# One run of steps over the second node pass and the mixed stage, with one output bank for the last three node chunks

## The chip, the cores and the metric

The kernel runs on one core of a Trainium2 chip. TensorE (PE in the profile), VectorE (DVE), ScalarE (ACT), GpSimd (POOL) and the queue of SyncE (SP) run side by side and meet at semaphores only. The metric is the device time of one launch in microseconds.

## The reference, cut to what matters

Two graph layers over 100,000 nodes of 64 values and 25,000 edges, each ahead of it a layer norm and a ReLU:

```python
h = jnp.maximum(_layernorm(x), 0.0)
x = x + L0(h, ...)    # messages of the edges, softmax over each node's edges, sum agg;
                      # h1 = (agg + h) @ W1, batch norm over all nodes, relu(h1) @ W2
h = jnp.maximum(_layernorm(x), 0.0)
x = x + relu(concatenate([h, neigh / count]) @ W + b)   # neigh: sum of h[src] over the edges of a node
```

Only nodes that are the destination of an edge have a non-zero `agg` or `neigh`. The kernel therefore does the second half of the work twice: once for every node as if it had no edge (the second node pass), and once more for the sources and destinations of the edges, whose results then overwrite the rows of the destination nodes (the mixed stage).

## The kernel before, in words

**Stages.** The first stages compute layer norms, messages and the batch-norm sums. The last two stages, with which this change deals, are:

- The second node pass (`run(e, NODES, second, lag=2, lead=1, unroll=4)` on TensorE, ScalarE and VectorE, L924, L1118, L1551): 49 chunks (`BC`) of 16 tiles of 128 rows, called N0 to N48 here.
- The mixed stage (`run(e, SECONDS, second, lag=2, lead=1, unroll=8)`, L929, L1121, L1554): 28 chunks of 14 tiles, called S0 to S27. Even ones hold sources of edges, odd ones destinations.

**A step.** `run` calls `second(at)` once for each chunk and, with `lag=2`, twice more to drain. In one call three chunks are in work: `now` goes through the two products of the first layer (`hidden_product` L809, `hidden` L1067, `first_product` L852, and the residual sum `first_residual` L1467), `ago` through the layer norm (`centre2` L1472 and L1475, `square2` L1086, `square_sum2` L1481, `root2` L1090, `norm2` L1485 and L1492), and `old` through the second layer (`turn_h1` L865, `copy_h1` L1074, `out_product` L881, `final` L1500). Every chunk is treated in two parts, u=0 and u=1. So each step of an engine is one fixed row of instructions, and the engines follow each other through semaphores.

**What the mixed stage has besides.** A source chunk first gets its aggregate added to its h (`add_agg`, L1445), from loads of `h_src` and `agg_src`. Every chunk of the mixed stage is then transposed by TensorE one step ahead of its own (`turn_h`, L795) and copied by ScalarE (`copy_h`, L1060). The turned sources are summed by a scan (L1507), and the destinations use those sums (L1524, L879).

**The banks.** The node pass puts the two parts of its output into two PSUM banks, `ps_o` and `ps_t[1]` (`o_bank`, L362). Each is opened with the bias (`set_bias`, L1080). The mixed stage needs `ps_t[1]` for `turn_h`, so there both parts of the output go through `ps_o`, one after the other: part 1 is opened only when VectorE has read part 0.

**The seam.** Between the two runs TensorE waits for all of `x1_done` and `fin_done` of the nodes (L925, L926), and the first source chunk is added, turned and copied on its own (L1553, L928, L1120), with nothing beside it. The mixed stage then fills up anew.

**The loads.** SyncE's program is a run of its own, `node2_io` (L669). It loads `h` and `x` of a node chunk four chunks ahead (L606, L607) and stores the results of the chunk four steps back (L637, L635). At its step 49 it issues the loads of S0 and S1 (`load2`, L640: L648, L652, L656, L661), after the last node results those of S2 and so on. GpSimd gathers `agg_src` during the node pass (L412), waits for all node stores and then scatters the finished destination rows into the output (L455), 14 transfers for each destination chunk.

Of the kernel before, what the change touches and what calls it, by code (L numbers as in the profile page):

```python
# [74 lines left out]

def run(e, part, step, lag=0, lead=0, unroll=2):

    first = 4 if unroll == 4 else 2 + (lag + 1) // 2 * 2
    rounds = max(0, (part.n - lead - first) // unroll)

    def alone(c):
        def at(d):
            if not 0 <= c + d < part.n:
                return None
            return Chunk(part, unroll, 0, c + d)
# [17 lines left out]
def build(nc, x, src, dst, edge_attr, w_edge, w1, gamma, beta, w2, w_out, b_out, out):  # L103
# [7 lines left out]
    BC = -(-N // BROWS)  # L111
# [11 lines left out]
    W = EJ * P  # L123
# [23 lines left out]
    with ExitStack() as ctx:  # L147
# [210 lines left out]
        def w_bank(ch, u):  # L358

            return ps_w  # L360

        def o_bank(ch, u):  # L362
            return ps_t[1] if ch.part is NODES and u == 1 else ps_o

# [99 lines left out]
        def _(e):  # L464
# [174 lines left out]

            def load2(ch):  # L640

                first = ch.part is SECONDS and early(ch)
# [16 lines left out]
                if not first:  # L659
                    e.wait_ge(x1_done, (ch.c + BC) * 2 - 2)  # L660
                e.dma_start(xb[ch.s][:, 0:W], pair_chunk(x_src if src_side else x_dst, ch)).then_inc(x2_in[ch.s], 16)  # L661

# [6 lines left out]
            def node2_io(at):  # L669
                if at(0) and at(-4):  # L670
                    load2_node(at(0), rows_of(at))
                if at(-3) and at(-4) is None:
                    keep_counts()
                if at(-1) and at(0) is None:
                    for s in range(2):
                        e.wait_ge(h_out[s], 16 * EC)
                        e.wait_ge(v_used[s], EC // 2)
                    e.wait_ge(inv_put, 32)
                    for c in range(2):
                        load2(Chunk(SECONDS, 2, 0, c))  # L680
                if at(-4):
                    store2_node(at(-4), last=at(-3) is None)

            run(e, NODES, node2_io, lag=4, lead=1, unroll=4)

            def edge2_io(at):
                if not early(at(0)):
                    load2(at(0))
# [5 lines left out]
        def _(e):  # L694
# [91 lines left out]
            def turn_h(ch, u):  # L786
# [4 lines left out]
                else:  # L791
                    e.wait_ge(h2_in[ch.s], (ch.w + 1) * 16)
                wait_past(e, t_copied, ch.c * 2 + u)
                for j in range(j0, j0 + n):
                    mm = e.transpose(ps_t[1][:, (j - j0) * P:(j - j0 + 1) * P],  # L795
                                     hin[ch.s][:, j * P:(j + 1) * P], ident[:, :])
# [95 lines left out]
            def second(at):  # L892


                now, ago, old, soon = at(0), at(-1), at(-2), at(1)
                ahead = now and soon and now.part is not NODES
                if now and not (now.part is NODES and ago is None):
# [25 lines left out]

            run(e, NODES, second, lag=2, lead=1, unroll=4)  # L924
            e.wait_ge(x1_done, 2 * BC)  # L925
            e.wait_ge(fin_done, 2 * BC)  # L926
            for u in range(2):
                turn_h(Chunk(SECONDS, 8, 0, 0), u)  # L928
            run(e, SECONDS, second, lag=2, lead=1, unroll=8)  # L929


        @block.scalar
        def _(e):
# [142 lines left out]
            def set_bias(ch, u):  # L1076

                n = quads(ch)[u][1]
                wait_past(e, fin_done, outs(ch) * 2 + (u - 1 if ch.part is NODES else u))
                e.activation(o_bank(ch, u)[:, 0:n * P], bias_sb[:, 0:n * P], ACT.Copy).then_inc(bias_set, 1)  # L1080
# [12 lines left out]
            def second(at):  # L1093
                now, ago, old, soon = at(0), at(-1), at(-2), at(1)
                ahead = now and soon and now.part is not NODES
                if now:
                    hidden(now, 0)
                if old and not is_source(old):
                    set_bias(old, 0)
                    if old.part is NODES:  # L1100
                        set_bias(old, 1)
                    copy_h1(old, 0)
                    copy_h1(old, 1)
# [4 lines left out]
                if ago:  # L1108
                    square2(ago)
                if old and is_dest(old):  # L1110
                    set_bias(old, 1)
# [4 lines left out]

            e.wait_ge(o_opened, 1)
            run(e, NODES, second, lag=2, lead=1, unroll=4)  # L1118
            for u in range(2):
                copy_h(Chunk(SECONDS, 8, 0, 0), u)  # L1120
            run(e, SECONDS, second, lag=2, lead=1, unroll=8)  # L1121


        @block.vector
        def _(e):
# [400 lines left out]
            def second(at):  # L1526
# [7 lines left out]
                if old and is_source(old):  # L1534
                    neighbours(old, first=at(-3) is None)
                    if now is None:
# [13 lines left out]

            run(e, NODES, second, lag=2, lead=1, unroll=4)  # L1551

            add_agg(Chunk(SECONDS, 8, 0, 0))  # L1553
            run(e, SECONDS, second, lag=2, lead=1, unroll=8)  # L1554

# [20 lines left out]
```

## Time and profile before

| | us |
|---|---|
| Median of 3 runs | 1403.85 (1398.94 to 1407.41) |
| Profiled execution, its own time | 1394.16 |
| Span of the profiled execution | 1392.4 |
| VectorE busy | 1144.0 (82%) |
| TensorE busy, matmuls | 981.5 (70%) |
| GpSimd busy | 992.3 (71%) |
| ScalarE busy | 858.9 (62%) |

The page's slices are 34.8 us each. The second node pass ends in the 31st slice, where the mixed stage begins. In rows of the time line the first number is the start of a group of like instructions, in us from the start of the span, the second how long the group took, and the bracket at the end says how long the engine sat idle before and what released it.

### The profile page before, as it was taken

To read this page: it belongs to the slowest core of one execution; us is meant where nothing else is said; L and a number is where in the kernel's file an instruction comes from. 1 tells how busy PE (TensorE), PEld (TensorE's weight loads), DVE (VectorE), ACT (ScalarE), POOL (GpSimd) and SP (SyncE) were. 2 spreads that over 40 slices of the span, in tenths; PEclk is the share of its full clock that TensorE was granted. 3 is DMA by queue.
4 is the path that set the end of the run, shared out by engine and by line. 5 is a ranking of instruction groups with operands and counts; after the bars stand their busy time and mean duration, and the time that the engine had idled before them with its cause. 6 is when DMAs were issued, how large, how long until landed. Compare 5 with 4: busy or idle time off the path is not lost. (4 is left out here: it accounts for less than half of the span.)

```text
span 1392.4 us, 23066 instructions
## 1 busy us (share of the span) xinstructions
PE 981.5 (70%) x6779; PEld 797.5 (57%) x6779; DVE 1144.0 (82%) x1292; ACT 858.9 (62%) x2161; POOL 992.3 (71%) x1052
## 2 busy tenths in 40 slices
PE   1766766677111223558999999999997888988871
PEld 1655656555001112446777777777775667777761
DVE  4999999688999997966888888888885688888870
ACT  2888888455068887745666666666664455555530
POOL 4777777677876777777777767777776077777775
PEclk9999999899555555668999999999998899999985
DMA  5888888997894114673656666677665455545420
GB/s 131 263 288 285 279 283 271 284 237 217 339 408 151 52 52 134 197 236 99 204 197 207 205 200 225 218 234 243 229 232 187 133 154 168 170 149 177 153 65 16
DMA packets 148047, 277.57 MB, mean 199 GB/s; under 512 B 51448, under 2 KB 81502, under 8 KB 147870
## 3 DMA queue, kind: packets, MB, share of 16 engines
q1 hardware_dynamic: 113278, 227.11, 48.3%
q0 software_dynamic: 34720, 49.90, 13.1%
q8 instruction: 20, 0.33, 0.1%
q14 instruction: 29, 0.24, 0.0%
HBM read 156.48 MB, written 121.97 MB: 200 GB/s over the span
## 5 line engine op out<-in xcount | busy, mean ns | idle before, releaser
L852 PEld LDWEIGHTS psum<-w_sb,yb 128*128 128x128 f32 x2352 | 279.5, 195 | 78.5 <-issue 70.2
L852 PE MATMUL psum<-w_sb,yb 128*128 128x64 f32 x2352 | 292.1, 278 | 18.7 <-DVE x1b L1467 15.6
L455 POOL DMA_INDIRECT out_dram<-reg_m,put_idx x196 | 195.3, 997 | 107.9 <-issue 94.3
L1067 ACT ACTIVATE yb<-psum,vecs 128x1024 f32<-128x1024 f32 (+1 forms) x154 | 179.2, 1164 | 117.2 <-PE psum L809 112.9
L412 POOL DMA_INDIRECT gb<-in_x_dram,dst_idx x196 | 200.4, 1022 | 69.2 <-issue 61.6
L438 POOL DMA_INDIRECT agg_tab<-reg_m,put_idx x196 | 196.7, 1003 | 62.4 <-issue 62.4
L412 POOL DMA_INDIRECT gb<-in_x_dram,src_idx x196 | 185.5, 946 | 74.0 <-issue 59.4
L412 POOL DMA_INDIRECT gb<-agg_tab,src_idx x196 | 185.7, 948 | 64.0 <-issue 59.4
L712 PE MATMUL psum<-hb 128*128 128x129 f32 x784 | 105.1, 289 | 81.4 <-DVE hb L1207 81.4
L881 PE MATMUL psum<-wa_blk,h1t 128*128 128x128 f32 x980 | 151.2, 286 | 0.2 <-ACT h1t L1074 0.2
L712 PEld LDWEIGHTS psum<-hb 128*128 128x128 f32 x784 | 95.8, 199 | 92.5 <-DVE hb L1207 80.4
L881 PEld LDWEIGHTS psum<-wa_blk,h1t 128*128 128x128 f32 x980 | 127.3, 195 | 36.5 <-ACT h1t L1074 36.5
L779 PE MATMUL psum<-ident,yb 128*128 128x128 f32 x98 | 24.5, 428 | 143.7 <-DVE yb L1321 143.7
L942 ACT ACTIVATE sq<-xc 128x64 f32<-128x64 f32 x392 | 94.3, 242 | 35.7 <-DVE xc L1174 34.9
L1481 DVE TENSOR_REDUCE st<-sq 128x16 f32<-128x1024 f32 (+1 forms) x77 | 89.7, 1165 | 29.3 <-ACT sq L1086 29.3
L809 PE MATMUL psum<-reg_a,w_dup 64*128 64x512 f32 x392 | 111.8, 647 | 1.4 <-ACT yb L1067 1.4
L779 PEld LDWEIGHTS psum<-ident,yb 128*128 128x128 f32 x98 | 19.0, 223 | 148.6 <-DVE yb L1321 106.1
L1492 DVE SCALAR_TENSOR_TENSOR hb<-xc,psum 128x1024 f32<-128x1024 f32 (+1 forms) x77 | 90.3, 1173 | 7.4
L1467 DVE TENSOR_TENSOR reg_a<-psum,reg_a 128x512 f32<-128x512 f32 x98 | 67.2, 686 | 29.1 <-PE psum L852 29.1
L944 ACT ACTIVATE sq<-xc 128x512 f32<-128x512 f32 (+1 forms) x77 | 56.7, 736 | 51.6 <-DVE xc L1174 51.6
L1086 ACT ACTIVATE sq<-xc 128x1024 f32<-128x1024 f32 (+1 forms) x77 | 78.2, 1015 | 14.5 <-DVE xc L1475 10.8
L1207 DVE SCALAR_TENSOR_TENSOR hb<-xc,psum 128x1024 f32<-128x1024 f32 (+1 forms) x63 | 74.9, 1189 | 7.8 <-DVE psum L1186 3.1
(187 smaller groups left out, 2167.4 us busy)
## 6 DMA issues: line engine op xcount, KB each, us to landing
reg_a<-in_x_dram SPq DMA_DIRECT2D x98, 512.0 KB, 5.9
ht_node<-reg_m SPq DMA_DIRECT2D x49, 512.0 KB, 3.5
reg_a<-ht_node SPq DMA_DIRECT2D x49, 512.0 KB
agg_tab<-zeros SPq DMA_DIRECT2D x50, 500.0 KB, 8.9
out_dram<-reg_a SPq DMA_DIRECT2D x48, 512.0 KB, 3.0
xb<-x_src SPq DMA_DIRECT2D x28, 448.0 KB, 5.0
xb<-x_dst SPq DMA_DIRECT2D x28, 448.0 KB, 3.5
x_src<-gb POOLq DMA_DIRECT2D x14, 448.0 KB, 5.8
```

The lines of the kernel that those rows point to most:

```text
L412: e.indirect_dma_start(gb[c % 2][:, t * D:(t + 1) * D], None, table, bass.IndirectOffsetOnAxis(ap=idx[:, tile_cols(c, t)], axis=0),).then_ ...
L438: e.indirect_dma_start(agg_tab, bass.IndirectOffsetOnAxis(ap=put_idx[:, tile_cols(c, t)], axis=0), reg_m[:, c * W + t * D:c * W + (t + 1) ...
L455: e.indirect_dma_start(out, bass.IndirectOffsetOnAxis(ap=put_idx[:, tile_cols(c, t)], axis=0), dest_x1[c % 4][:, t * D:(t + 1) * D], None, ...
L712: e.matmul(ps_g[:, 0:P + 1], hb[ch.s][:, j, 0:P], hb[ch.s][:, j, :], start=(first and j == 0), stop=False, skip_group_check=True)
L809: mm = e.matmul(ps_z[:, a, 0:n * P], w1_dup[a * D:(a + 1) * D, :], h[a * D:(a + 1) * D, :], start=True, stop=True)
L852: mm = e.matmul(w_bank(ch, u)[:, (2 * j + a) * D:(2 * j + a + 1) * D], yb[u][:, (a * 4 + j) * P:(a * 4 + j + 1) * P], w2_sb[:, :], start=T ...
L881: mm = e.matmul(o, h1t[u][:, j * P:(j + 1) * P], wa_blk[:, :], start=False, stop=(j == n - 1), skip_group_check=True)
L942: e.activation(sq[:, t * D:(t + 1) * D], xc[ch.s][:, t * D:(t + 1) * D], ACT.Square, accum_out=st[ch.s][:, 1, t:t + 1])
L1067: e.activation(yb[u][:, :].rearrange("p (a q) -> p a q", a=2)[:, :, 0:n * P], ps_z[:, :, 0:n * P], ACT.Relu, bias=shift_c, scale=scale_c). ...
L1086: e.activation(sq[:, 0:n], xc[ch.s][:, 0:n], ACT.Square).then_inc(l_squared, 1)
L1481: e.tensor_reduce(st[ch.s][:, 1, 0:ch.tiles], tile_rows(sq, ch), AX.X, ALU.add).then_inc(l_ssq, 1)
L1492: e.scalar_tensor_tensor(out=hb[ch.s][:, 0:ch.pairs, 0:P], in0=pair_rows(xc[ch.s], ch), scalar=0.0, in1=across(ch, ps_rstd2), op0=ALU.max, ...
```

## The change

The two runs become one row of steps. `run` gets `before` and `after`: a step at the end of one part can see chunks of the other. The node pass has no lag of its own any more; the step of N48 already adds, turns and copies S0, the step of S0 also does the layer norm of N48 and the output of N47, and the step of S1 the output of N48. Since `ps_t[1]` is then needed for turned chunks, the outputs of N46, N47 and N48 go through `ps_o` alone (`two_banks`). `turn_h` of S0 waits for the last use of `ps_t[1]` as an output bank (`fin_done` at 92, the results of N45). SyncE issues the loads of S0 and S1 at its step 44 instead of 49, and `load2` is cut into rows (h, aggregate, counts) and x, so that those of S2 and S3 can stand between the last node stores.

```diff
-def run(e, part, step, lag=0, lead=0, unroll=2):
+def run(e, part, step, lag=0, lead=0, unroll=2, before=None, after=None):
...
-            if not 0 <= c + d < part.n:
+            k = c + d
+            if k < 0 and before:
+                return Chunk(before, 4, 0, before.n + k)
+            if k >= part.n and after:
+                return Chunk(after, 8, 0, k - part.n)
+            if not 0 <= k < part.n:
...
+        def two_banks(ch):
+            return ch.part is NODES and not (isinstance(ch.c, int) and ch.c >= BC - 3)
+
         def o_bank(ch, u):
-            return ps_t[1] if ch.part is NODES and u == 1 else ps_o
+            return ps_t[1] if two_banks(ch) and u == 1 else ps_o
...
             def load2(ch):
+                load2_rows(ch)
+                load2_x(ch)
...
-                if at(-1) and at(0) is None:
+                if at(4) and at(5) is None:
...
                     for c in range(2):
                         load2(Chunk(SECONDS, 2, 0, c))
+                if at(-4) and at(-2) is None:
+                    ch = Chunk(SECONDS, 2, 0, 2 if at(-3) else 3)
+                    load2_rows(ch)
+                    if at(-3) is None:
+                        load2_x(Chunk(SECONDS, 2, 0, 2))
                 if at(-4):
                     store2_node(at(-4), last=at(-3) is None)
-
-            run(e, NODES, node2_io, lag=4, lead=1, unroll=4)
+                if at(-4) and at(-3) is None:
+                    load2_x(Chunk(SECONDS, 2, 0, 3))
+
+            run(e, NODES, node2_io, lag=4, lead=5, unroll=4)
...
                 wait_past(e, t_copied, ch.c * 2 + u)
+                if isinstance(ch.c, int) and ch.c == 0:
+                    e.wait_ge(fin_done, 2 * (BC - 3))
...
-                ahead = now and soon and now.part is not NODES
+                ahead = now and soon and soon.part is not NODES
...
-            run(e, NODES, second, lag=2, lead=1, unroll=4)
-            e.wait_ge(x1_done, 2 * BC)
-            e.wait_ge(fin_done, 2 * BC)
-            for u in range(2):
-                turn_h(Chunk(SECONDS, 8, 0, 0), u)
-            run(e, SECONDS, second, lag=2, lead=1, unroll=8)
+            run(e, NODES, second, lead=1, unroll=4, after=SECONDS)
+            run(e, SECONDS, second, lag=2, lead=1, unroll=8, before=NODES)
...
-                wait_past(e, fin_done, outs(ch) * 2 + (u - 1 if ch.part is NODES else u))
+                wait_past(e, fin_done, outs(ch) * 2 + (u - 1 if two_banks(ch) else u))
...
-                    if old.part is NODES:
+                    if two_banks(old):
                         set_bias(old, 1)
...
-                if old and is_dest(old):
+                if old and not is_source(old) and not two_banks(old):
                     set_bias(old, 1)
```

VectorE at the seam, before: from the second residual sum of N48 to that of S0 (L1467 is the residual sum, L1500 the final one, L1445 the added aggregate; `reg_a` holds nodes, `x1b0` S0).

```order
L1467 TENSOR_TENSOR reg_a<-psum,reg_a 128x512
L1472 TENSOR_REDUCE psum<-reg_a 128x16
L1475 SCALAR_TENSOR_TENSOR xc0<-psum,reg_a 128x1024
L1500 SCALAR_TENSOR_TENSOR reg_a<-psum,reg_a 128x512
L1481 TENSOR_REDUCE st0<-sq 128x16
L1485 RECIPROCAL psum<-st0 128x16
L1492 SCALAR_TENSOR_TENSOR hb0<-xc0,psum 128x8x128
L1500 SCALAR_TENSOR_TENSOR reg_a<-psum,reg_a 128x512 x3
L1445 TENSOR_TENSOR hin0<-hin0,reg_m 128x896
L1467 TENSOR_TENSOR x1b0<-psum,xb0 128x512
L1445 TENSOR_TENSOR hin0<-hin0,reg_m 128x896
L1467 TENSOR_TENSOR x1b0<-psum,xb0 128x384
```

The same place after the change, where L1484, L1517 and L1462 are the residual sum, the final one and the added aggregate:

```order
L1484 TENSOR_TENSOR reg_a<-psum,reg_a 128x512
L1489 TENSOR_REDUCE psum<-reg_a 128x16
L1492 SCALAR_TENSOR_TENSOR xc0<-psum,reg_a 128x1024
L1517 SCALAR_TENSOR_TENSOR reg_a<-psum,reg_a 128x512
L1498 TENSOR_REDUCE st0<-sq 128x16
L1484 TENSOR_TENSOR x1b0<-psum,xb0 128x512
L1502 RECIPROCAL psum<-st0 128x16
L1509 SCALAR_TENSOR_TENSOR hb0<-xc0,psum 128x8x128
L1517 SCALAR_TENSOR_TENSOR reg_a<-psum,reg_a 128x512
L1462 TENSOR_TENSOR hin0<-hin0,reg_m 128x896
L1484 TENSOR_TENSOR x1b0<-psum,xb0 128x384
```

The first residual sum of S0 has moved into the layer norm of N48, and the two last final sums of N48 have moved into the step of S1. S0's own aggregate is added a step earlier, ahead of this piece.

TensorE at the seam, before: from the last product of N48 (`yb1`) to the first products of S1 (L865 turns a normed chunk, L881 is the output product, L795 turns h, L809 and L852 are the products of the first layer).

```order
L852 MATMUL psum<-w2_sb,yb1 128x64 x8
L865 MATMUL psum<-ident,hb1 128x128 x8
L881 MATMUL psum<-wa_blk,h1t0 128x128 x4
L881 MATMUL psum<-wa_blk,h1t1 128x128 x4
L865 MATMUL psum<-ident,hb0 128x128 x8
L881 MATMUL psum<-wa_blk,h1t0 128x128 x4
L881 MATMUL psum<-wa_blk,h1t1 128x128 x4
L795 MATMUL psum<-ident,hin0 128x128 x7
L809 MATMUL psum<-ht0,w1_dup 128x512 x2
L795 MATMUL psum<-ident,hin1 128x128 x4
L809 MATMUL psum<-ht1,w1_dup 128x384 x2
```

After the change, from the first product of S0 to the one of S1 (L888, L904, L818, L832 and L875 in the same order as the five above):

```order
L832 MATMUL psum<-ht0,w1_dup 128x512 x2
L875 MATMUL psum<-w2_sb,yb1 128x64 x8
L888 MATMUL psum<-ident,hb1 128x128 x8
L818 MATMUL psum<-ident,hin1 128x128 x4
L832 MATMUL psum<-ht1,w1_dup 128x384 x2
L904 MATMUL psum<-wa_blk,h1t0 128x128 x4
L818 MATMUL psum<-ident,hin1 128x128 x3
L875 MATMUL psum<-w2_sb,yb0 128x64 x8
L904 MATMUL psum<-wa_blk,h1t1 128x128 x4
L832 MATMUL psum<-ht0,w1_dup 128x512 x2
```

What stood as two drained steps with only turning and output products is now spread between the products of S0 and S1.

## Rows read from the trace of the kernel before

**Rows 1.** The page: busy time, and granted clock in the slices.
```profile
PE 981.5 (70%) x6779; PEld 797.5 (57%) x6779; DVE 1144.0 (82%) x1292; ACT 858.9 (62%) x2161; POOL 992.3 (71%) x1052
...
PEclk9999999899555555668999999999998899999985
```

**Rows 2.** Windows: stretch, its length, busy per engine, granted clock, DMA share, GB/s.
```profile
1000.00:1047.60 47.60, 47.60 (x352) 37.70 (x352) 41.23 (x51) 31.65 (x44) 36.33 (x41) 1.00 0.72 244
...
1063.00:1068.00 5.00, 4.55 (x21) 4.32 (x22) 1.63 (x3) 1.77 (x3) 3.78 (x5) 0.50 0.60 216
1056.00:1096.50 40.50, 29.46 (x146) 21.93 (x145) 16.82 (x20) 14.70 (x22) 13.60 (x15) 0.74 0.39 128
1090.00:1097.00 7.00, 7.00 (x28) 5.38 (x28) 2.92 (x5) 1.51 (x2) 0.00 (x0) 0.50 0.17 37
1107.00:1174.00 67.00, 60.50 (x452) 48.52 (x452) 55.37 (x66) 36.56 (x55) 44.79 (x46) 1.00 0.53 164
1174.00:1340.00 166.00, 147.92 (x1088) 118.48 (x1089) 140.06 (x163) 90.89 (x138) 119.52 (x120) 0.98 0.49 157
```

**Rows 3.** Time line of VectorE around the seam and in the mixed stage.
```profile
1047.58 0.69 DVE L1467 TENSOR_TENSOR reg_a<-psum,reg_a 128x512 f32<-128x512 f32 x1 [0.50 <-PE psum L852]
...
1067.37 0.69 DVE L1500 SCALAR_TENSOR_TENSOR reg_a<-psum,reg_a 128x512 f32<-128x512 f32 x1 [3.37 <-PE psum L881]
...
1079.68 0.69 DVE L1467 TENSOR_TENSOR x1b<-psum,xb 128x512 f32<-128x512 f32 x1 [9.07 <-PE psum L852]
1084.07 1.09 DVE L1445 TENSOR_TENSOR hin<-hin,reg_m 128x896 f32<-128x896 f32 x1 [3.70 <-DMA reg_m<-agg_src]
...
1096.54 0.56 DVE L1467 TENSOR_TENSOR reg_m<-psum,xb 128x384 f32<-128x384 f32 x1 [2.79 <-PE psum L852]
...
1106.70 0.55 DVE L1467 TENSOR_TENSOR x1b<-psum,xb 128x384 f32<-128x384 f32 x1
...
1110.36 0.69 DVE L1500 SCALAR_TENSOR_TENSOR reg_m<-psum,reg_m 128x512 f32<-128x512 f32 x1 [0.86 <-PE psum L881]
...
1116.35 0.56 DVE L1467 TENSOR_TENSOR reg_m<-psum,xb 128x384 f32<-128x384 f32 x1 [1.43 <-PE psum L852]
...
1135.74 0.56 DVE L1467 TENSOR_TENSOR reg_m<-psum,xb 128x384 f32<-128x384 f32 x1 [1.50 <-PE psum L852]
```

**Rows 4.** Time line of TensorE: a node step, the slowed turning, groups of the mixed stage.
```profile
1039.59 1.13 PE L809 MATMUL psum<-reg_a,w_dup 64*128 64x512 f32 x4
...
1047.31 1.04 PE L865 MATMUL psum<-ident,hb 128*128 128x128 f32 x8
1048.29 1.13 PE L809 MATMUL psum<-reg_a,w_dup 64*128 64x512 f32 x4
...
1063.45 1.97 PE L865 MATMUL psum<-ident,hb 128*128 128x128 f32 x8 [4.42 <-DVE hb L1492]
...
1118.30 0.55 PE L795 MATMUL psum<-ident,hin 128*128 128x128 f32 x3
1118.68 1.90 PE L852 MATMUL psum<-w_sb,yb 128*128 128x64 f32 x16
```

**Rows 5.** Time line of SyncE's queue: a node load, S0's loads, S2's aggregate.
```profile
1004.94 0.49 SPq L607 DMA_DIRECT2D reg_a<-in_x_dram  x1
...
1039.02 0.33 SPq L648 DMA_DIRECT2D hin<-h_src  x1
...
1042.32 0.98 SPq L661 DMA_DIRECT2D xb<-x_dst  x1
```

**Rows 6.** Landing of all loads of L652, then L661 in 1035 to 1060.
```profile
DMA to landing us min/median/max: 5.1/5.5/10.5
DMA to landing us min/median/max: 10.8/10.8/10.8
```

**Rows 7.** Time line of GpSimd: end of the gathers, the scatters.
```profile
1077.47 0.58 POOL L419 DMA_DIRECT2D agg_src<-gb  x1 [4.79 <-DMA gb<-agg_tab,src_idx]
1114.35 1.01 POOL L455 DMA_INDIRECT out_dram<-reg_m,put_idx  x1 [36.31 <-issue]
...
1380.31 0.97 POOL L455 DMA_INDIRECT out_dram<-reg_m,put_idx  x1 [0.30 <-issue]
```

More of the change, by code:

```diff
@@ L82, in at @@
         def at(d):
-            if not 0 <= c + d < part.n:
+            k = c + d
[4 more added lines that the diff above has]
+            if not 0 <= k < part.n:
                 return None
-            return Chunk(part, unroll, 0, c + d)
+            return Chunk(part, unroll, 0, k)
         step(at)
@@ L640, in load2, with load2_rows @@
             def load2(ch):
+                load2_rows(ch)
+                load2_x(ch)
+            def load2_rows(ch):
                 first = ch.part is SECONDS and early(ch)
@@ L658, in load2, with load2_x @@
                             .then_inc(inv_in[ch.h], 16)
-                if not first:
+            def load2_x(ch):
+                if not early(ch):
                     e.wait_ge(x1_done, (ch.c + BC) * 2 - 2)
-                e.dma_start(xb[ch.s][:, 0:W], pair_chunk(x_src if src_side else x_dst, ch)).then_inc(x2_in[ch.s], 16)
+                e.dma_start(xb[ch.s][:, 0:W], pair_chunk(x_src if is_source(ch) else x_dst, ch)).then_inc(x2_in[ch.s], 16)
             def keep_counts():
@@ L680, in node2_io @@
                         load2(Chunk(SECONDS, 2, 0, c))
+                if at(-4) and at(-2) is None:
[3 more added lines that the diff above has]
+                        load2_x(Chunk(SECONDS, 2, 0, 2))
                 if at(-4):
                     store2_node(at(-4), last=at(-3) is None)
-            run(e, NODES, node2_io, lag=4, lead=1, unroll=4)
+                if at(-4) and at(-3) is None:
+                    load2_x(Chunk(SECONDS, 2, 0, 3))
+            run(e, NODES, node2_io, lag=4, lead=5, unroll=4)
             def edge2_io(at):
-                if not early(at(0)):
+                if at(0).c >= 4:
                     load2(at(0))
@@ L1094, in second @@
                 now, ago, old, soon = at(0), at(-1), at(-2), at(1)
-                ahead = now and soon and now.part is not NODES
+                ahead = now and soon and soon.part is not NODES
                 if now:
@@ L1117, in _ @@
             e.wait_ge(o_opened, 1)
[L1118 to L1121, printed above, removed]
+            run(e, NODES, second, lead=1, unroll=4, after=SECONDS)
+            run(e, SECONDS, second, lag=2, lead=1, unroll=8, before=NODES)
         @block.vector
@@ L1534, in second @@
                 if old and is_source(old):
-                    neighbours(old, first=at(-3) is None)
+                    neighbours(old, first=isinstance(old.c, int) and old.c == 0)
                     if now is None:
@@ L1549, in second @@
                     mean(ago, last=now is None)
-            run(e, NODES, second, lag=2, lead=1, unroll=4)
-            add_agg(Chunk(SECONDS, 8, 0, 0))
-            run(e, SECONDS, second, lag=2, lead=1, unroll=8)
+            run(e, NODES, second, lead=1, unroll=4, after=SECONDS)
+            run(e, SECONDS, second, lag=2, lead=1, unroll=8, before=NODES)
 _INS = ["x", "src", "dst", "edge_attr_64", "L0_gnn_W_edge", "L0_gnn_W1", "L0_gnn_gamma", "L0_gnn_beta",
```

## The prediction

> **What bounds the kernel now.** I read the page first. VectorE is busy for 82% of the span, no other engine for more than 71%, and the granted clock has two low digits in the slices of the seam [rows 1]. That share says little of the seam itself, so I went to windows by stage. In the node pass TensorE has no gap at all: 47.60 us busy in 47.60, at full clock. In the mixed stage TensorE has 60.50 of 67.00 and VectorE 55.37 of 67.00; neither is full, and they wait for each other in a fixed pattern. Between them lies a stretch of 40.50 us in which VectorE has 16.82 us of work and TensorE 29.46, part of it at the lower clock [rows 2]. That stretch is the seam, and the change is there and nowhere else.
>
> The time line of VectorE shows how the seam is made up [rows 3]. The step of N48 begins with the second residual sum of N47 at 1047.58. Then come two drained steps; the final sum of N48 waits 3.37 us for TensorE. S0's first residual sum comes at 1079.68 after 9.07 us of nothing, and S2's aggregate waits 3.70 us for its load. The step of S2, from which every step has three full chunks again, begins at 1096.54 with the second residual sum of S1. From 1047.58 to 1096.54 are 48.96 us. A steady pair of mixed steps runs from 1116.35 to 1135.74, 19.39 us, or 9.70 a step. The step of S2 itself, 1096.54 to 1106.70, took 10.16.
>
> The idle time also costs clock. After TensorE had waited 4.42 us, eight transposes took 1.97 us where they took 1.04 before [rows 4], and the granted clock reads 0.50 in 1063 to 1068 and again in 1090 to 1097 [rows 2]: the 1.2 GHz level instead of 2.4. The Trainium skill (TensorE: Matmul & The Clock Gate, section HAM oscillation — how this bites in real kernels) says that gaps of TensorE make the array start cold again, and the two low stretches agree. By it alone, closing the gaps gives back about half of the slowed time, the 4.55 and 7.00 busy us of those two windows, so some 5.8 us; this is inside the 48.96 and I do not add it.
>
> **Part 1: the three steps instead of the seam.** After the change exactly three steps lie between the same two points: N48, S0 and S1. Their length I take from TensorE, which is full in the node pass.
> - A node step is 8.70 us on TensorE: from the L809 group at 1039.59 to the same group of the next step at 1048.29 [rows 4].
> - N48 gets the seven transposes of S0. Eight take 0.98 (1047.31 to 1048.29), so seven 0.86; the three of a second part take 0.38 (1118.30 to 1118.68) [rows 4], which gives nearly the same, 0.9. Sum: 9.6.
> - S0 has the groups of a node step, and the seven transposes of S1; its second hidden product has three pairs instead of four, a quarter of 1.06 less. Sum: 9.3.
> - S1 has in addition a first product of twelve instead of sixteen matmuls, a quarter of 1.9 less [rows 4]. Sum: 8.9.
>
> Together 27.8 us if TensorE never waits. VectorE has 41.23 us of work in 47.60 of the node pass [rows 2], 7.5 a step, and gets one more addition of 1.09 [rows 3] in N48 and in S1: at most 8.6, so it stays below TensorE. ScalarE has 31.65 in 47.60, 5.8 a step, and two copies more. So no other engine becomes the bound by its work.
>
> **Part 2: one output bank for N46 to N48.** No instruction is added: the same two openings, products and final sums. What is added is an order. The opening of part 1 waits for the final sum of part 0, on ScalarE; queued behind it are the copy of the next chunk's second part and `root2`, and for these TensorE and VectorE wait. The node rows don't show this, the destination steps of the mixed stage do: there the final sum of part 0 waits 0.86 for TensorE [rows 3]. From below: nothing, where the first product covers it. From above: the mixed pace of 9.70 a step in all three, 29.1 against 27.8, so 1.3 us; and 0.86 on top in each, 2.6 more, if the longer node chunks (eight pairs, not seven) do not fit the pattern. I take 1.0, near the mixed rows since their steps have the same order, so the three steps take 28.8 us. From this 48.96 - 28.8 = 20.2 us go away.
>
> **Part 3: the step of S2.** It is a usual mixed step now and was 10.16 after the slow stretch; a usual one is 9.70. Some 0.5 us more goes. Sum so far 20.7.
>
> **Part 4: the moved loads of S0 and S1.** SyncE issues seven transfers at its step 44 instead of 49. From the first to the last issue took 1039.02 to 1042.32 and 0.98, 4.3 us [rows 5]. Behind them stand a store, whose results come later than that (SyncE waits for them anyway), and the loads of N45 on. The `x` of N45 is issued at 1004.94 [rows 5] and first used some 12.9 us later: the second hidden product of N48 begins at 1048.29 [rows 4], that of N45 so three steps of 8.70 earlier at 1022.2, and its first one, which needs the load, about half a step before that. What was issued in the burst landed up to 10.8 us late [rows 6], and the DMA share was 0.72 at 244 GB/s before it [rows 2]. If the load of N45 became as slow as that, 2.1 us of cover are left. I put the move at nothing; without the cover it would be a few us once. Nothing is lost on the other side either, since S0's loads landed long before their use already.
>
> **Part 5: the loads of S2 and S3.** `load2_rows` of S2 is issued after the store of N46, so at the start of the step of S0, and its aggregate is added at the start of the step of S1: about 9 us less 1 us of issue, 8.3 us. Its landing is 5.5 in the median and 10.5 at most [rows 6]; the worst one is the very load of S2, with GpSimd's last gathers beside it, for which VectorE waited 3.70 us [rows 3]. In the changed kernel the gathers are still going on beside it (they end at 1077.47 [rows 7]). So between nothing and 10.5 - 8.3 = 2.2 us are lost; the other rows of this line are near the median, and I take 0.3. The x of S2 and S3 and the last node stores have a full step or more to spare.
>
> The Trainium skill (DMA: Bandwidth & Descriptors, section Issuing engines are not separate DMA queues) speaks against counting on the median here: transfers of SyncE and GpSimd run on the same DMA engines and interleave. The trace agrees in so far as the longest landing lies beside gathers; by the rule the 2.2 us would be paid, and the sum would be about 2 us smaller.
>
> **Part 6: does the shift reach the end?** Everything from S2 on is unchanged and only starts earlier. GpSimd comes next: its gathers end at 1077.47 plus 0.6, and the first final sum of a destination, at 1110.36 now, moves to about 1090, so 12 us stay between [rows 3, 7]. The scatters run from 1114.35 to 1380.31 [rows 7]: 14 transfers a chunk at 0.97 plus 0.30 each are 17.8 us, less than the 19.39 of a pair. GpSimd keeps up, and is late by a constant only. The shift arrives whole.
>
> **The sum.** 20.2 + 0.5 - 0.3 = 20.4 us. The span of 1392.4 goes to 1372.0 and the profiled execution of 1394.16 to 1373.8. This execution was 9.7 us faster than the median of the runs, 1403.85, and faster than the fastest of them; nothing in the seam tells why, so I take the difference as it is: 1403.85 - 20.4 = 1383.4 us, 1.5% less.
>
> **The rivals.**
> 1. The forecast: 20.4 us go, 1383.4. By the bounds of the parts, from 22 us (27.8 for the steps, less 0.5 if even the first sum of a step can begin earlier) to 15 us (29.1 and 2.6 for the steps, 2.2 for the load): 1381 to 1389.
> 2. The three steps don't close up. The load of S2 lands late, TensorE waits, and its clock falls as it did after the wait of 4.42 us. For: the late landing of S2, and 0.50 in two windows. Against: in the changed kernel TensorE has work of N48 in the same steps. Price: one step at half the clock, 8.7 us more, with 2.2 for the load: 9 to 10 us are left, 1394.
> 3. The shift is taken back by GpSimd or by the last stores. For: GpSimd is busy 119.52 of 166.00 in the mixed stage and comes 3.3 us after the first final sum. Against: the 17.8 against 19.39. To take back all, its chunk would have to take as long as the pair. Time 1403.9, no change.
> 4. Slower: the clock stays low. In the node pass TensorE is the bound, so each step at the lower level costs up to 8.7 us. If the burst of loads at step 44 starves N45 and TensorE then runs at the 1.2 GHz level through four steps, 34.8 us are lost and 20.4 gained: 1418. It decides from three such steps on (26 us). For: the clock did fall at both waits. Against: 1.00 in the node pass and 0.98 to 1.00 in the mixed stage [rows 2], where TensorE has waits of about 1 us in each step.
> 5. The change doesn't do what it says, because a wait of the old seam has survived, the one of `turn_h` on `fin_done`. It asks for the results of N45, the last instruction of VectorE in the step before, and TensorE first turns N46, whose norm is one instruction earlier: nothing to wait for. I hold it together with rival 3.
>
> **How the numbers follow.** Forecast 0.83, rival 2 0.10, rivals 3 and 5 0.04, rival 4 0.03. The runs of the kernel before lie 8.5 us apart, so a median may be some 4 us off. The forecast's own range is then 1377 to 1392; the 8 in 10 range I give is 1376 to 1392, since all that is left out is under 2 in 10. What a measurement can tell from no change is about 0.5%, 7 us. Faster by more: the forecast and most of rival 2, 0.92. Within 7 us: 0.05. Slower: 0.03.
>
> **What would show it.** In the profile of the changed kernel: VectorE's steps N48, S0 and S1 with 28 to 30 us together, and no idle time over 2 us in them; the granted clock at 1.00 through the seam; the first scatter near 1094 and the last near 1360; the node pass up to N47 as before. Wrong would be the sum if VectorE waits for the aggregate of S2 over 2.2 us, if a node step after 44 is longer than 8.7, if the steady pair is not 19.39, or if the first final sum of a destination moves by 20 us and the end does not.

## The result and the profile after

The changed kernel takes 1395.27 us in the median of nine runs (1387.37 to 1397.29), the kernel before beside it on the same chip 1406.10 (1397.8 to 1411.37). The ratio is 0.9912, with an interval of 0.9888 to 0.9937. So the change makes the kernel faster, by 9 to 16 us with 12 the likeliest. The forecast was 1383.4 us and 20.4 us less; the result lies above its range of 1376 to 1392.

The profiled execution took 1395.27 us with a span of 1393.5. The page shows the same instructions as in [rows 1], with TensorE busy for 13.9 us more. The two digits of 8 at the seam, in the 31st and 32nd slice, are 9 now; but the low digits from the 8th to the 19th slice are there as before, and the 38th is 8 where it was 9:

```profile
PE 995.4 (71%) x6779; PEld 807.4 (58%) x6779; DVE 1143.9 (82%) x1292; ACT 858.9 (62%) x2161; POOL 995.3 (71%) x1052
...
PEclk9999999888655555665999999999999999999885
```

Here is VectorE through the same stretch as [rows 3] (start, duration, operation, and in brackets the idle time before it with what ended it):

```profile
1045.11 0.69 DVE L1484 TENSOR_TENSOR reg_a<-psum,reg_a 128x512 f32<-128x512 f32 x1 [0.43 <-PE psum L875]
...
1053.29 1.08 DVE L1462 TENSOR_TENSOR hin<-hin,reg_m 128x896 f32<-128x896 f32 x1
1054.29 0.68 DVE L1484 TENSOR_TENSOR reg_a<-psum,reg_a 128x512 f32<-128x512 f32 x1
...
1063.43 0.69 DVE L1484 TENSOR_TENSOR reg_a<-psum,reg_a 128x512 f32<-128x512 f32 x1 [0.98 <-PE psum L875]
...
1071.54 1.09 DVE L1462 TENSOR_TENSOR hin<-hin,reg_m 128x896 f32<-128x896 f32 x1
1072.55 0.55 DVE L1484 TENSOR_TENSOR x1b<-psum,xb 128x384 f32<-128x384 f32 x1
...
1081.04 0.56 DVE L1484 TENSOR_TENSOR reg_m<-psum,xb 128x384 f32<-128x384 f32 x1 [0.92 <-PE psum L875]
...
1094.34 1.09 DVE L1462 TENSOR_TENSOR hin<-hin,reg_m 128x896 f32<-128x896 f32 x1 [4.71 <-DMA reg_m<-agg_src]
1095.35 0.55 DVE L1484 TENSOR_TENSOR x1b<-psum,xb 128x384 f32<-128x384 f32 x1
...
1101.03 0.69 DVE L1517 SCALAR_TENSOR_TENSOR reg_m<-psum,reg_m 128x512 f32<-128x512 f32 x1 [2.88 <-PE psum L904]
...
1107.03 0.56 DVE L1484 TENSOR_TENSOR reg_m<-psum,xb 128x384 f32<-128x384 f32 x1 [1.43 <-PE psum L875]
```

The second residual sums at 1054.29, 1063.43, 1072.55 and 1081.04 bound the steps of N48, S0 and S1: 9.14, 9.12 and 8.49, together 26.75 us where the old seam took 48.96. That is better than forecast. (0.4 us of it went in front: the step before, 1045.11 to 1054.29, is 9.18, where the one in the kernel before was 8.76. S0's add stands at its end.) But the next two steps, S2 and S3, take 14.31 and 11.68, together 25.99 against 19.39 for a steady pair and 19.81 before (1096.54 to 1116.35). VectorE waits 4.71 us in S2 for an aggregate, as it had waited 3.70 at 1084.07 [rows 3], and after it TensorE, now slow, keeps it waiting 2.88. From the start of N48's step to that of S4 it is 52.74 us, before 68.77: 16.0 us less. The windows show the two halves (stretch, length, busy time by engine, granted clock, DMA share, GB/s):

```profile
1054.30:1081.00 26.70, 26.70 (x204) 21.66 (x202) 23.12 (x29) 19.13 (x29) 15.46 (x17) 1.00 0.65 198
...
1087.00:1093.00 6.00, 2.29 (x19) 2.09 (x19) 2.59 (x4) 2.66 (x5) 0.00 (x0) 1.00 0.13 53
...
1092.00:1100.00 8.00, 4.52 (x17) 3.12 (x18) 3.75 (x4) 2.37 (x3) 0.00 (x0) 0.57 0.32 89
...
1107.00:1340.00 233.00, 211.03 (x1452) 167.35 (x1450) 186.21 (x217) 120.81 (x183) 160.38 (x163) 0.92 0.48 153
```

Through the three steps TensorE is full, at clock 1.00. In 1087 to 1093 hardly anything is busy, GpSimd not at all, and the DMA share is 0.13, as much as two engines of sixteen. After it the clock falls. In the rest of the mixed stage it is 0.92, where the first execution of before had 0.98 to 1.00 [rows 2].

SyncE's time line names what moves in that empty stretch. The store of N48 goes out first, three loads right behind it:

```profile
1080.15 0.27 SPq L643 DMA_DIRECT2D out_dram<-reg_a  x1
1081.62 0.34 SPq L675 DMA_DIRECT2D xb<-x_dst  x1
1082.01 0.43 SPq L660 DMA_DIRECT2D hin<-h_src  x1
1082.55 0.37 SPq L664 DMA_DIRECT2D reg_m<-agg_src  x1
```

The load of L664 issued at 1082.55 is the aggregate of S4; of its line the landing times, and in the list of DMA issues the store before it, are:

```profile
DMA to landing us min/median/max: 5.4/5.6/11.7
...
out_dram<-reg_a SPq DMA_DIRECT2D x1, 424.0 KB
```

The 11.7 is that of S4's load: 1082.55 and 11.7 are 1094.25, and the add that waited begins at 1094.34. The only store of 424 KB is N48's: the last node chunk has 106 partitions to store, all others have 128. So the suspicion was that this store runs on two DMA engines only and holds up what is queued behind it. In the kernel before, the same store went out at 1069.64 and the worst load of [rows 6], that of S2, at 1073.45.

### The profile page after: what moved, and what is told of

The parts are those of the page before. It is cut to its first block and busy times, and to the rows that moved or that the text cites. A ratio compares the mean times of both kernels' runs of the same rounds, so it can differ in the third digit from the quotient of the medians.

```text
span 1393.5 us, 23032 instructions
## 1 busy us (share of the span) xinstructions
PE 995.4 (71%) x6779; PEld 807.4 (58%) x6779; DVE 1143.9 (82%) x1292; ACT 858.9 (62%) x2161; POOL 995.3 (71%) x1052
## 5 line engine op out<-in xcount | busy, mean ns | idle before, releaser
L875 PEld LDWEIGHTS psum<-w_sb,yb 128*128 128x128 f32 x2352 | 281.9, 196 | 79.0 <-issue 70.6
L875 PE MATMUL psum<-w_sb,yb 128*128 128x64 f32 x2352 | 294.8, 279 | 16.3 <-DVE x1b L1484 16.3
L904 PE MATMUL psum<-wa_blk,h1t 128*128 128x128 f32 x980 | 153.6, 288 | 0.0
L904 PEld LDWEIGHTS psum<-wa_blk,h1t 128*128 128x128 f32 x980 | 129.9, 198 | 37.5 <-ACT h1t L1093 36.0
L832 PE MATMUL psum<-reg_a,w_dup 64*128 64x512 f32 x392 | 115.4, 666 | 1.4 <-ACT yb L1086 1.4
L1484 DVE TENSOR_TENSOR reg_a<-psum,reg_a 128x512 f32<-128x512 f32 x98 | 67.3, 686 | 36.5 <-PE psum L875 36.5
L1509 DVE SCALAR_TENSOR_TENSOR hb<-xc,psum 128x1024 f32<-128x1024 f32 (+1 forms) x77 | 90.3, 1173 | 7.4
L1093 ACT ACTIVATE h1t<-psum 128x512 f32<-128x512 f32 x126 | 67.5, 583 | 23.7 <-PE psum L888 20.5
```

The costliest lines, as they stand in the source:

```text
L832: mm = e.matmul(ps_z[:, a, 0:n * P], w1_dup[a * D:(a + 1) * D, :], h[a * D:(a + 1) * D, :], start=True, stop=True)
L875: mm = e.matmul(w_bank(ch, u)[:, (2 * j + a) * D:(2 * j + a + 1) * D], yb[u][:, (a * 4 + j) * P:(a * 4 + j + 1) * P], w2_sb[:, :], start=T ...
L904: mm = e.matmul(o, h1t[u][:, j * P:(j + 1) * P], wa_blk[:, :], start=False, stop=(j == n - 1), skip_group_check=True)
L1509: e.scalar_tensor_tensor(out=hb[ch.s][:, 0:ch.pairs, 0:P], in0=pair_rows(xc[ch.s], ch), scalar=0.0, in1=across(ch, ps_rstd2), op0=ALU.max, ...
```

## The experiments

Ratios are to the kernel before on the same chip, with their 95% interval. Where no diff is shown, the kernel is one of the two, unchanged.

### The last node store split

Both kernels got the same edit: 106 partitions as 96 and 10, the same bytes.

```
-   e.dma_start(rest_view(out), node_x1[ch.q][OVERP:P, :])
+   e.dma_start(rest_view(out)[32 - OVERP:P - OVERP, :], node_x1[ch.q][32:P, :])
+   e.dma_start(rest_view(out)[0:32 - OVERP, :], node_x1[ch.q][OVERP:32, :])
-   e.wait_ge(out_stored[q], 16 * used(BC, 4, q))
+   e.wait_ge(out_stored[q], 16 * (used(BC, 4, q) + (q == (BC - 1) % 4)))
```

> The changed kernel, with the last node store (106 partitions, 424 KB) issued as two transfers of 96 and 10 partitions, nothing else. Store theory: in the changed kernel's trace the aggregate of S4 landed 11.7 us after its issue and VectorE waited 4.71 us, because the 106-partition store issued just ahead of it runs on few of the 16 DMA engines (about 50 GB/s, DMA share one tenth, for 8 us) and the load's shares queue behind it. Then the landing falls to the usual 5.6 us, VectorE's wait goes, the steps of S2 and S3 take 19.4 us instead of 26.0, and the time falls by 5 to 7 us, to a ratio of about 0.987 against the kernel before. Gather theory (my prediction's part 5: the load is late because of GpSimd's last gathers): landing and wait stay, ratio 0.991.

> The kernel before, with the same split of the last node store and nothing else. Store theory: the 3.70 us wait of VectorE for the aggregate of S2 goes, and part of the low clock behind it; 3 to 6 us faster, ratio 0.996 to 0.998. Gather theory: no change, 1.000.

> The changed kernel unchanged, for a second trace. In its first trace the granted clock was below 1.00 in six of twelve pairs of mixed steps, each such pair some 2.5 us longer than 19.4, which cost 10 us against the first trace of the kernel before. If the dips belong to the changed kernel, they are there again, five to seven of them. If they fall by chance, their number differs here (0 to 4), and the time with it by 2.5 us each.

> The kernel before unchanged, for a second trace. Its first traced execution, 1394.16 us, was about 12 us faster than the median of its runs. If the dips fall by chance, this trace shows more than the one or two long pairs of the first, and a time nearer 1406 with it: 12 us would be five more dips, or a longer stretch of low clock at the start of the second node pass. If the kernel before has no dips, the mixed pairs are at 19.4 us as in the first trace and the 12 us lie elsewhere.

Of the changed kernel with the split store, these are the landing of the aggregate loads and the window of S2's step:

```profile
DMA to landing us min/median/max: 5.1/5.4/7.2
...
1086.00:1094.00 8.00, 7.10 (x59) 6.16 (x59) 6.63 (x9) 4.97 (x9) 0.00 (x0) 1.00 0.54 158
```

The worst landing falls from 11.7 to 7.2, the wait is gone, and S2 and S3 take 9.51 and 9.65 us, a steady pair. From N48's step to S4's it is 45.9 instead of 52.7 (54.8 in the second execution). The median goes from 1394.44 (1378.6 to 1399.49; ratio 0.9924, 0.9896 to 0.9952) to 1387.53 (1386.34 to 1392.10; ratio 0.9888, 0.9859 to 0.9917), 6.9 us less. The two measures agree.

In the kernel before, the aggregate's add no longer waits and the seam from N48 to S2 shrinks from 48.96 to 39.8:

```profile
1084.59 0.69 DVE L1468 TENSOR_TENSOR x1b<-psum,xb 128x512 f32<-128x512 f32 x1 [7.76 <-PE psum L853]
1085.19 1.08 DVE L1446 TENSOR_TENSOR hin<-hin,reg_m 128x896 f32<-128x896 f32 x1
```

Not all of these 9.2 us are the store's. From the start of N48's step to S0's first residual sum, ahead of the late load, it is 29.95 us here (1054.64 to 1084.59) and 32.10 before [rows 3], and 0.8 of these 2.2 us have come up before the store is issued (N48's last final sum begins 20.5 us after its step does, not 21.3, and the clock is 0.92 in this stretch, not 0.84). So some 7 us of the old seam were this store, about as much as in the changed kernel. This run alone does not clear GpSimd's gathers, to which I had put the late load, since in it they ended at 1071.76, ahead of the load. The changed kernel does: there the gathers end at 1078.44, the load is issued at 1082.55 and lands as late, with GpSimd idle. But the median of the kernel before with the split store came out only 2.5 us lower (1402.66), and its ratio of 0.9982 (0.9949 to 1.0014) can't be told from no change.

In the traced execution the rest went in the stage behind. Each row is a stretch of the mixed stage from S4 on; first the kernel before run a second time, then the changed kernel run a second time:

```profile
1115.70:1340.00 224.30, 204.43 (x1419) 162.97 (x1417) 180.10 (x211) 116.67 (x176) 156.01 (x158) 0.92 0.50 156
```

```profile
1100.00:1260.00 160.00, 142.67 (x1062) 113.78 (x1060) 135.02 (x157) 87.84 (x132) 115.96 (x118) 1.00 0.52 165
...
1100.00:1340.00 240.00, 209.40 (x1534) 168.34 (x1532) 200.90 (x235) 126.97 (x192) 173.24 (x175) 0.97 0.48 150
```

The kernel before runs this stage with the clock at 0.98 to 1.00 once [rows 2] and at 0.92 another time. From S4's step to the end of the span it took:

| kernel, execution | N48's step begins | N48 to S4 | S4 to end | span |
|---|---|---|---|---|
| before, first | 1047.6 | 68.8 | 276.1 | 1392.4 |
| before, second | 1046.6 | 69.1 | 284.0 | 1399.7 |
| before, split store | 1054.6 | 58.9 | 287.7 | 1401.3 |
| changed, first | 1054.3 | 52.7 | 286.5 | 1393.5 |
| changed, second | 1045.2 | 54.8 | 276.9 | 1376.9 |
| changed, split store | 1051.9 | 45.9 | 287.6 | 1385.4 |

So 8 to 12 us hang on dips of the clock that come in one execution and not in another, in both kernels. The first execution of before, from which I worked, was one almost without them; so was the second one of the changed kernel. Those two differ by 15.5 us in span, of which 14.0 are in the seam.

### TensorE's gaps in the mixed stage filled

TensorE is busy 199.07 us of 223.65 in the first execution of before, and its gaps lie in the destination steps. To see whether the dips follow from them, I put multiplies whose result nobody reads into the two gaps of each such step, in both kernels:

```
+   def fill(n):
+       for _ in range(2):
+           e.matmul(ps_t[1][:, 0:n], ident[:, :], bias_sb[:, 0:n], start=True, stop=True)
    ...
+   if now and is_dest(now):            # ahead of the second half's first product
+       e.wait_ge(t_copied, now.c * 2 + 2)
+       fill(512)
    ...
+   if now and is_dest(now):            # ahead of turning the next chunk
+       fill(400)
```

> The kernel before, with four extra matmuls (two of 512 and two of 400 columns, into a bank that is free then, result unused) in each destination step of the mixed stage, placed just ahead of TensorE's two waits of 1.2 and 0.9 us in that step. Work of about 1.9 us in waits of 2.1 us, so by itself it costs and gives nothing. Clock theory (the mixed stage of both kernels runs at 19.4 us a pair or with dips to the lower level that make a pair 20.1 to 22 us, and the dips follow TensorE's gaps): no low clock between S4 and S27, 276 us from the step of S4 to the end as in the fastest trace, where two other traces had 284 and 288; median about 1397, ratio 0.994. If the gaps have nothing to do with the dips, the dips stay, and the ratio is 1.000 or a little above.

> The changed kernel with the same four matmuls in each destination step. Clock theory: 276 us from the step of S4 to the end. If the missing part of my forecast beyond the store is only more dips in the changed kernel's mixed stage, its distance to the kernel before with the same matmuls is that of the seam alone, 15 us (68.9 against 52.7 and 54.8 us from the step of N48 to that of S4, in two traces each). If something else of the change costs time, the distance stays at the 11 us measured without them. Median about 1381, ratio 0.983.

> Split store and the extra matmuls on the changed kernel. Clock theory: 46 us from the step of N48 to that of S4 and 276 from there, so 23 us below the kernel before with the extra matmuls and some 7 below the changed kernel with them; median about 1374, ratio 0.978. If the gaps are not what the dips follow: 1387, as with the split alone.

> Split store and the extra matmuls on the kernel before. The split alone took 10 us out of the seam in the trace (58.9 against 68.9 from the step of N48 to that of S4) but only 2.5 us off the median, which I put to more dips behind it. Clock theory: with the extra matmuls the 10 us arrive, median about 1387, ratio 0.987. Otherwise the ratio stays at 0.998 or so.

In all four the clock is 1.00 from 1120 to 1340 and TensorE is busy for all of these 220 us. From S4 to the end it is 281.3 us in each, so the spread of 276 to 288 is gone. Here are the multiplies of the changed kernel with both edits, on TensorE's time line:

```profile
1169.67 1.98 PE L911 MATMUL psum<-bias_sb,ident 128*128 128x512 f32 x4
1171.50 1.45 PE L876 MATMUL psum<-w_sb,yb 128*128 128x64 f32 x12
1173.55 1.51 PE L911 MATMUL psum<-bias_sb,ident 128*128 128x400 f32 x4
1174.90 0.60 PE L819 MATMUL psum<-ident,hin 128*128 128x128 f32 x4
```

They take 1.83 us (1169.67 to 1171.50) and 1.35, more than the gaps. That is why a pair is 19.9 instead of 19.39, and why 281.3 is not 276. All four medians lie above what was expected, by 5 to 14 us; 5.3 of that are these longer pairs.

By medians, before with the filling is 1401.97 (ratio 0.9983, 0.9949 to 1.0016) and the changed kernel 1392.22 (0.9886, 0.9839 to 0.9933), 9.8 us apart. By traces the distance from N48 to S4 is 64.1 against 55.7. It is smaller than without filling, as the multiplies mend the old seam too (at 1086 to 1097 its clock is 1.00, where it fell to 0.50 without them) and make the three new steps 29.8 instead of 26.75. The split store with filling gives 1387.85 in the changed kernel (0.9859, 0.9813 to 0.9904), 4.4 less than filling alone. In the kernel before it gives 1400.26 (0.9948, 0.9915 to 0.9981), 1.7 less, and 2.3 by the trace (64.1 to 61.8). The expected 10 us for that one were wrong. The 2.3 lie ahead of S0's first residual sum, where the late load is not waited for (32.1 us from N48's step with filling alone, 29.8 with both). From there to S0's second sum it is 4.3 us in both: the multiplies in the step of S1 take the time in which VectorE would wait for the load, and they keep the clock up behind it.

### Less filling, and only behind the seam

The same multiplies with 336 and 248 columns, and only from S5's step on, so that both seams stay as they are; and one more run for the output banks:

```
-   if now and is_dest(now):
+   if now and is_dest(now) and not (isinstance(now.c, int) and now.c < 4):
```
```
    def two_banks(ch):
-       return ch.part is NODES and not (isinstance(ch.c, int) and ch.c >= BC - 3)
+       return False
```

> The kernel before, with four shorter extra matmuls (two of 336 and two of 248 columns) in each destination step from S5 on, none in the seam. In the earlier traces 512 and 400 columns took 1.83 and 1.35 us, longer than the waits of 1.24 and 0.93, kept the clock at 1.00 and made a pair 19.9 us. Clock theory: at 1.2 and 0.9 us the pair stays at 19.4, the clock at 1.00 from S5 on, 276 us from the step of S4 to the end, and the seam is that of the kernel before (69 us from the step of N48 to that of S4). Median about 1399, ratio 0.994. If the extra matmuls only worked because they left no gap at all, dips come back and the ratio is near 1.000.

> The changed kernel with the same shorter matmuls from S5 on. With the dips out of both mixed stages and both seams as they are, the distance to before_light is the seam alone: 15 us (69 against 54), median about 1384, ratio 0.984. If the distance is 11 us as without them, the change costs 4 us somewhere outside the seam and the dips.

> The changed kernel with the split store and the shorter matmuls: 46 us from N48 to S4 and 276 from there. Median about 1378, ratio 0.980, 8 us below after_light and below every kernel so far. If the split has no worth of its own, it is equal to after_light.

> The changed kernel with one output bank for all 49 node chunks instead of the last three, to measure what my part 2 put at 1.0 us for three steps. If the order of one bank costs what I took, a node step is 9.0 us instead of 8.70, and the time is 14 us longer. If it costs the whole difference to the mixed pace, the step is 9.6 and the time 44 us longer. If the products cover it, as the 26.75 us of the three steps in the changed kernel's trace suggest, the step stays at 8.70 and the time at 1394.

The mixed stage of the kernel before, then of the changed kernel, then of the changed kernel with the split store, each with the light filling:

```profile
1120.70:1350.00 229.30, 228.36 (x1617) 178.91 (x1614) 193.85 (x226) 125.28 (x189) 167.19 (x169) 1.00 0.50 156
```

```profile
1106.20:1335.00 228.80, 227.85 (x1612) 178.42 (x1610) 193.33 (x226) 125.25 (x189) 166.66 (x169) 1.00 0.50 156
```

```profile
1100.90:1330.00 229.10, 228.03 (x1613) 178.57 (x1612) 193.64 (x226) 125.25 (x189) 166.86 (x169) 1.00 0.50 156
```

| with light filling | median (range) | ratio | N48's step begins | N48 to S4 | S4 to end |
|---|---|---|---|---|---|
| before | 1396.52 (1389.42 to 1398.63) | 0.9936 (0.9901 to 0.9971) | 1053.6 | 67.2 | 274.6 |
| changed | 1383.42 (1380.83 to 1387.14) | 0.9847 (0.9820 to 0.9874) | 1053.5 | 52.7 | 274.5 |
| changed, split store | 1376.70 (1369.02 to 1377.49) | 0.9785 (0.9757 to 0.9814) | 1055.0 | 45.9 | 274.8 |

This is the cleanest comparison: N48's step begins within 1.5 us in all three, the stage behind is alike within 0.3, and what is left is the seam. The change brings 14.5 us by the traces and 13.1 by the medians; the split store another 6.8 and 6.7. Together they bring 19.8 us, about the 20.4 that had been forecast for the change alone. The filling by itself saves 9.4 us on the kernel before and 11 to 12 on the changed kernel, and all three edits make the fastest version here, 29 us under the kernel before.

The run with one output bank in all node steps took 1411.27 us, and its node steps are 9.09 apart on VectorE:

```profile
981.82 0.69 DVE L1484 TENSOR_TENSOR reg_a<-psum,reg_a 128x512 f32<-128x512 f32 x1 [0.82 <-PE psum L875]
...
990.91 0.69 DVE L1484 TENSOR_TENSOR reg_a<-psum,reg_a 128x512 f32<-128x512 f32 x1 [0.82 <-PE psum L875]
```

Against 8.70 [rows 4] one bank costs 0.39 us a step, and the wait is 0.82 where it was 0.43 with two banks. TensorE's time line shows where it comes from. First a step with one bank, then one of the changed kernel that still has two:

```profile
984.65 1.90 PE L875 MATMUL psum<-w_sb,yb 128*128 128x64 f32 x16
986.76 1.13 PE L904 MATMUL psum<-wa_blk,h1t 128*128 128x128 f32 x8 [0.21 <-ACT psum L1099]
```

```profile
1030.54 1.90 PE L875 MATMUL psum<-w_sb,yb 128*128 128x64 f32 x16
1032.28 1.11 PE L904 MATMUL psum<-wa_blk,h1t 128*128 128x128 f32 x8
```

The second output product (L904) starts 2.11 us after the group ahead of it, not 1.74. It waits for ScalarE to open the bank (L1099), the order that part 2 of the prediction described.

## Why the prediction was wrong

- **Parts 1 and 2, the three steps with one bank: right in kind, 2 us too long.** 26.75 us, forecast 28.8. VectorE waits 0.98 and 0.92 at most, and TensorE is full:

```profile
1053.60 1.04 PE L888 MATMUL psum<-ident,hb 128*128 128x128 f32 x8
...
1057.06 0.49 PE L818 MATMUL psum<-ident,hin 128*128 128x128 f32 x3
1057.39 1.90 PE L875 MATMUL psum<-w_sb,yb 128*128 128x64 f32 x16
1059.21 1.13 PE L904 MATMUL psum<-wa_blk,h1t 128*128 128x128 f32 x8
...
1063.16 1.04 PE L888 MATMUL psum<-ident,hb 128*128 128x128 f32 x8
...
1070.58 1.55 PE L875 MATMUL psum<-w_sb,yb 128*128 128x64 f32 x12
1071.96 1.04 PE L888 MATMUL psum<-ident,hb 128*128 128x128 f32 x8
...
1080.76 0.94 PE L912 MATMUL psum<-ident,hb 128*128 128x128 f32 x7
```

  From one turning (L888, then L912) to the next, the steps last 9.56, 8.80 and 8.80 us, 27.16 in all, where part 1 had 9.6, 9.3 and 8.9. S0's step was put too long: its second first-layer product has twelve matmuls, not the sixteen of the sum. Part 2's 1.0 us was not paid. By itself one bank costs 0.39 a node step, 1.2 us for three. But three of the seven transposes (L818, 0.33 us) now stand just where TensorE paused in the step with one bank alone, so the sum counted this time twice. The last 0.4 us are those that went in front: behind S0's add, VectorE begins N48's step later.
- **Part 4, the moved loads: right.** The node steps behind step 44 keep 8.7 us; only the last one ahead of N48's is 9.18, with S0's add at its end.
- **Part 5, the loads: the step that failed.** Two sentences of it. The late landing of 10.5 us was put down to GpSimd's gathers "beside it", and from this a cost of 0.3 followed for S2. The load of S2 in fact cost nothing: its add at 1071.54 waits for nothing. And "the last node stores have a full step or more to spare" looked only at when a store must be done, not at what it does to the loads behind it. The store of N48 delays the load that is issued next, whichever that is: S2's before, S4's after the change. I had moved it with its step and asked nothing of it. The sum let the whole of the old seam's 48.96 us go, but some 7 of them were this store's, and they came along to S2 and S3.
- **Part 3 and part 6, "Everything from S2 on is unchanged": fell with it.** The steps of S2 and S3 cost 26.0 us (28.0 in the second execution) instead of 19.4. These 6.6 to 8.6 us are the mis-sized term: 4.7 to 6.5 us of wait for the aggregate, and the rest the clock at 0.50 for some 7 us (10 in the second) as TensorE ran dry. The split store gives back 6.8 to 8.9 us by the traces and 6.9 in the median. So the seam, up to S4, gave 14 to 16 us instead of 20. The rest of the miss, 2 to 5 us down to the median, lies outside the seam and is not settled (below).
- **Rival 2 was the near one.** It named a late load and a fallen clock, at 9 to 10 us for 1394, and the kernel took 1395. But it put them at S2, inside the three steps, where nothing of the kind happened; that its 1394 is so near is luck of the place. GpSimd keeps up, as said against rival 3: the first scatter comes at 1105.03, 9.3 us earlier, and the last at 1381.41:

```profile
1105.03 1.02 POOL L463 DMA_INDIRECT out_dram<-reg_m,put_idx  x1 [26.01 <-issue]
...
1381.41 0.97 POOL L463 DMA_INDIRECT out_dram<-reg_m,put_idx  x1 [0.30 <-issue]
```

- **The last scatter did not move, but not for a lasting reason.** It stands 1.1 us after the one in [rows 7], since this execution reached N48 6.7 us later and has more dips behind S4. The second execution of the changed kernel, in the same clock as the first one of before, ends 15.5 us earlier. One execution of each kernel would have hidden the gain altogether: 1392.4 against 1393.5 in span.
- **What stays open.** In the seam 14 to 16 us are gained, by medians 10.8 and by the ratio 8.9 to 15.7. Whether the 2 to 5 us between the two are more dips in the changed kernel on average is within the spread and not settled. With the filling, where the traces show next to no dips, the two measures differ by 1.4 us.

The trace says two engines in sixteen for the store (share 0.13, at 53 GB/s, in a stretch with nothing else). By the Trainium skill (DMA: Bandwidth & Descriptors, section Why a DMA increments its semaphore by 16 and not by 1) a hardware-issued transfer uses the largest count up to 16 that divides its slowest dimension. By that rule 106 partitions use 2 engines, 96 use 16 and 10 use 10; the trace agrees for the 106. For the 96 and the 10 no view counts the engines; with them the late landing is gone.

## What to carry to other kernels

When a step is moved, ask of each transfer in it what it does to the ones queued behind it, and look at its partition count: a remainder chunk of 106 partitions at 0.13 of the DMA engines made the load behind it land 5 to 7 us late wherever it stood (10.5 us before, 11.7 and 13.5 after, against medians of 5.5 to 6.3), and splitting it in two showed no cost. A worst landing time in a view belongs to a place; look at what was issued just ahead of it before blaming other traffic. And take the base from more than one execution, comparing the granted clock stage by stage, before working out a sum of 20 us against it.

## What the runs showed of the hardware

Short gaps of TensorE were enough for dips of the clock. A destination step has two, of 0.8 to 1.3 us, in a pair of 19.4 us, and TensorE was busy for 90% of the stage. Without filling, six pairs of the changed kernel's first trace took 20.1 to 22.0 us; with it, in seven traces, none from S4 on took over 19.5 (fewer columns) or 20.0 (more). Here is a dip of the changed kernel, the same pair of multiplies in the slow part and out of it:

```profile
1155.71 1.11 PE L818 MATMUL psum<-ident,hin 128*128 128x128 f32 x4 [0.81 <-DVE hin L1462]
...
1160.62 0.63 PE L904 MATMUL psum<-wa_blk,h1t 128*128 128x128 f32 x2
...
1163.97 0.39 PE L904 MATMUL psum<-wa_blk,h1t 128*128 128x128 f32 x2
```

```profile
1145.00:1165.00 20.00, 17.95 (x119) 14.55 (x118) 14.96 (x18) 9.86 (x16) 12.30 (x13) 0.83 0.49 157
1165.00:1184.00 19.00, 16.83 (x127) 13.37 (x126) 15.93 (x19) 10.62 (x16) 13.58 (x15) 1.00 0.52 165
```

A mean of 0.92 over the 233 us shown above, between 1.00 and 0.50, is 37 us at the lower level; the 0.97 over 240 us of the second execution is 14. Giving TensorE some 2 us of useless work a pair removed nearly all of them and made the kernels 9 to 12 us faster. The Trainium skill (TensorE: Matmul & The Clock Gate, section HAM oscillation — how this bites in real kernels) tells of a kernel in which TensorE waits for a DMA after each group of matmuls, and each next group starts cold. The trace agrees that idle gaps are behind it; here gaps of about 1 us for another engine, repeated, went with it.

The other surprise is at the start of the second node pass, in the first execution of the changed kernel and then in the second:

```profile
628.00:668.00 40.00, 38.89 (x188) 28.91 (x188) 19.56 (x22) 17.37 (x21) 30.28 (x32) 0.65 0.27 90
```

```profile
628.00:668.00 40.00, 37.64 (x254) 29.65 (x252) 27.41 (x32) 22.34 (x29) 30.56 (x32) 0.91 0.39 128
```

TensorE is busy nearly all the time in both, yet a mean of 0.65 means 28 of these 40 us at 0.50 in the one, and 0.91 means 7 in the other. This moves the start of N48's step, the second part of what two executions of one kernel differ by: in the three traces with 0.91 it begins at 1045 to 1048 us, in those with 0.63 to 0.74 at 1052 to 1055, in both kernels (the run with one bank in all node steps left out). Its cause is open.
